# The side sums of layers 6 and 7 moved beside the low-rank mixture, and grouped-attention projections as three fp32r products

## The diff under test

The side sums of conditionings 6 and 7 leave the grouped stage. Each half of the low-rank stage now does two conditionings (four jobs of 24 background steps, not two). After every unit it takes 2 or 11 background steps, by the kind of unit, and 8 ahead of the half; before, it took 4 after every unit. The late factors are stored to DRAM and loaded again by the grouped stage. The grouped projections of the query, key and gate, save those of the first steps, are three fp32r products in place of one fp32 product: weights and x are each split in a high part and a rest by GpSimd, those of queries and keys head by head after the centring. The values' projection stays fp32. The diff cut to its core:

```diff
+LATE = 6, 7
@@ wkv_vector
+        if l == LATE[1]:
+            e.wait_ge(*k[f"late_stored{j % 2}"].at(16))
@@ wkv_finish
+    if l in LATE:
+        e.tensor_tensor(k.nb[j % 2][:, :], k.nb[j % 2][:, :], k.db[j % 2][:, :], ALU.mult).then_inc(k["late_factor"].up(), 1)
+    else:
+        e.tensor_tensor(k.factors[SLOT[l]][:, ct, :], k.nb[j % 2][:, :], k.db[j % 2][:, :], ALU.mult).then_inc(k["factor_ready"].up(), 1)
@@ class Lora
+    SIDE = 8, 2, 11
@@ lora_vector
-        background = wkv_vector(k, e, [(4 + h, 0), (4 + h, 1)])
+        background = wkv_vector(k, e, [(4 + 2 * h, 0), (4 + 2 * h, 1), (5 + 2 * h, 0), (5 + 2 * h, 1)], 2)
+        step(background, m.SIDE[0])
...
-            step(background, 4)
+            step(background, m.SIDE[1 + i])
@@ lora_scalar
-        background = wkv_scalar(k, e, [(4 + h, 0), (4 + h, 1)])
+        background = wkv_scalar(k, e, [(4 + 2 * h, 0), (4 + 2 * h, 1), (5 + 2 * h, 0), (5 + 2 * h, 1)])
...
-            if x:
-                step(background, 4)
+            step(background, m.SIDE[1 + units[x - 1][1]] if x else m.SIDE[0])
@@ grouped_vector, grouped_scalar: all steps of their background are gone
-    background = wkv_vector(k, e, [(6, 0), (6, 1), (7, 0), (7, 1)])
...
-    background = wkv_scalar(k, e, [(6, 0), (6, 1), (7, 0), (7, 1)], True)
@@ grouped_project
-    mm(e, bank[:, :], [(m.wqk[:, c, hd * D:(hd + 1) * D], k.XC[:, c, half(f % 2)]) for c in range(CT)]).then_inc(k["g_projected"].up(), 1)
+    if f < 2:
...
+        pairs = [(m.wqk[:, c, cols], k.XC[:, c, half(f)]) for c in range(CT)]
+    else:
+        e.wait_ge(*k["g_split_x"].at(2))
+        e.wait_ge(*k["g_split_qk"].at(5 * (f // 2 - 1) + j + 1))
+        pairs = grouped_split_pairs(k, m.wqs[f // 2 % 2], cols, f)
     bank = grouped_free(k, e, f, j)
+    mm(e, bank[:, :], pairs).then_inc(k["g_projected"].up(), 1)
@@ grouped_project_gate: the same, fp32 where f == 0
@@ new
+def grouped_split_weights(k, e, raw, parts, done):
+    e.tensor_copy(parts[0][:, :, :], raw[:, :, :]).then_inc(k["g_high"].up(), 1)
+    e.wait_ge(*k["g_high"].at(k["g_high"].total - k["g_high"].base))
+    e.tensor_tensor(parts[1][:, :, :], raw[:, :, :], parts[0][:, :, :], ALU.subtract).then_inc(k[done].up(), 1)
+
+def grouped_pool(k, e):
+    m, D = k.grouped, k.grouped.D
+    e.wait_ge(*k["g_projected"].at(3))
+    grouped_split_x(k, e, 1)
...
+    for g in range(m.KV):
+        e.wait_ge(*k["load_g_gates"].at(16 * (g + 1)))
+        if g > 1:
+            e.wait_ge(*k["g_gate"].at(8 * g - 8))
+        grouped_split_weights(k, e, m.wg, m.wgs[g % 2], "g_split_gates")
+        if not g:
+            grouped_split_x(k, e, 0)
+            continue
+        e.wait_ge(*k["g_centred"].at(g + 1))
...
+        for hd in (m.R, 0, 1, 2, 3):
+            cols = slice(hd * D, (hd + 1) * D)
+            grouped_split_weights(k, e, m.wqk[:, :, cols], [w[:, :, cols] for w in m.wqs[g % 2]], "g_split_qk")
```

More of the change, by code:

```diff
@@ L98, in __init__ @@
         self.db = [b(f"wkv_db{i}", [P, TOK]) for i in range(2)]
+        self.late = nc.dram_tensor("late_factors", [2, CT, P, TOK], F32).ap()
         self.high = self.base
@@ L225, in wkv_finish @@
     e.wait_ge(*k["wkv_num"].at(j + 1))
-    e.tensor_tensor(k.factors[SLOT[l]][:, ct, :], k.nb[j % 2][:, :], k.db[j % 2][:, :], ALU.mult).then_inc(k["factor_ready"].up(), 1)
+    if l in LATE:
+        e.tensor_tensor(k.nb[j % 2][:, :], k.nb[j % 2][:, :], k.db[j % 2][:, :], ALU.mult).then_inc(k["late_factor"].up(), 1)
+    else:
+        e.tensor_tensor(k.factors[SLOT[l]][:, ct, :], k.nb[j % 2][:, :], k.db[j % 2][:, :], ALU.mult).then_inc(k["factor_ready"].up(), 1)
 def wkv_exp(k, e, j):
@@ L278, in condition_vector @@
 def condition_vector(k, e, l, h):
-    e.wait_ge(*k["factor_ready"].at(2 * l))
+    if l in LATE:
+        e.wait_ge(*k[f"load_factor{l}"].at(16))
+    else:
+        e.wait_ge(*k["factor_ready"].at(2 * l))
     e.wait_ge(*k["sigmoid"].at(2 * l + h + 1))
@@ L1734, in lora_sync, with lora_late_sync, late_factor_sync @@
         e.dma_start(a[:, :, :], d[name]).then_inc(k["load_r_down"].up(16), 16)
+def lora_late_sync(k, e):
+    for l in LATE:
+        for ct in range(CT):
+            j = 2 * l + ct - 2
+            e.wait_ge(*k["late_factor"].at(j - 2 * LATE[0] + 3))
+            e.dma_start(k.late[l - LATE[0], ct], k.nb[j % 2][:, :]).then_inc(k[f"late_stored{j % 2}"].up(16), 16)
+def late_factor_sync(k, e, l):
+    e.dma_start(k.factors[SLOT[l]][:, :, :], k.late[l - LATE[0]].rearrange("c p t -> p c t")).then_inc(k[f"load_factor{l}"].up(16), 16)
 def lora_vector(k, e):
@@ L1998, in __init__ @@
         k.at(k.high)
-        self.wgv = b("g_wgv", [P, CT, (R + 1) * D])
+        self.wg, self.wv = b("g_wg", [P, CT, R * D]), b("g_wv", [P, CT, D])
         self.sq, self.turn = [b(f"g_sq{i}", [P, HALF]) for i in range(2)], [b(f"g_turn{i}", [P, HALF]) for i in range(2)]
@@ L2013, in __init__ @@
         self.end = k.base
+        k.at(k.low)
+        self.xs = [b(f"g_xs{i}", [P, CT, TOK], F32R) for i in range(2)]
+        self.wgs = [[b(f"g_wgs{j}{i}", [P, CT, R * D], F32R) for i in range(2)] for j in range(2)]
+        self.wqs = [[b(f"g_wqs{j}{i}", [P, CT, (R + 1) * D], F32R) for i in range(2)] for j in range(2)]
+        assert k.base <= k.high
 def both(a):
@@ L2051, in grouped_sync @@
         quantised_chunk(k, e, i)
+    for i in range(2):
+        e.wait_ge(*k[f"late_stored{i}"].at(32))
+    late_factor_sync(k, e, 6)
+    e.wait_ge(*k["conditioned"].at(10))
     for g in range(m.KV):
+        if g == 1:
+            late_factor_sync(k, e, 7)
         if g:
             grouped_swap_sync(k, e, 2 * g - 2)
+            if g > 1:
+                e.wait_ge(*k["g_split_qk"].at(5 * g - 5))
+            else:
+                grouped_swap_sync(k, e, 1)
+                e.wait_ge(*k["g_projected"].at(10))
+            e.dma_start(m.wqk[:, :, :], d["g_qk"][g]).then_inc(k["load_g_qk"].up(16), 16)
+            e.wait_ge(*k["g_split_gates"].at(g))
+            if g == 1:
+                e.wait_ge(*k["g_gate"].at(4))
+        e.dma_start(m.wg[:, :, :], d["g_gv"][g][:, :, 0:m.R * m.D]).then_inc(k["load_g_gates"].up(16), 16)
+        if g > 1:
             grouped_swap_sync(k, e, 2 * g - 1)
-            e.wait_ge(*k["g_projected"].at(10 * g))
-            e.dma_start(m.wqk[:, :, :], d["g_qk"][g]).then_inc(k["load_g_qk"].up(16), 16)
+        if g:
+            e.wait_ge(*k["g_value"].at(2 * g))
+        e.dma_start(m.wv[:, :, :], d["g_gv"][g][:, :, m.R * m.D:]).then_inc(k["load_g_values"].up(16), 16)
         if g > 1:
@@ L2061, in grouped_sync @@
             e.dma_start(m.wo[:, :, :], d["g_wo"][g - 1]).then_inc(k["load_g_wo"].up(16), 16)
-            e.wait_ge(*k["g_gate"].at(8 * g))
-        e.dma_start(m.wgv[:, :, :], d["g_gv"][g]).then_inc(k["load_g_gv"].up(16), 16)
-        if g:
             quantised_chunk(k, e, g + 1)
@@ L2253, in grouped_vector, with grouped_last_vector @@
                 quantised_greatest(k, e, (0, 1, 3, 5, 6).index(n))
[L2254 to L2259, removed]
+    grouped_last_vector(k, e)
+def grouped_last_vector(k, e):
     a = k.grouped.STEPS - 1
@@ L2294, in grouped_last_vector @@
     quantised_weights(k, e, 2)
-    run_out(background)
     arrive(k, e)
@@ L2396, in grouped_scalar @@
                 grouped_log(k, e, new)
-                if n % 2:
-                    step(background, 1)
                 grouped_root(k, e, new, 0, 2)
@@ L2416, in grouped_scalar @@
                 grouped_copy(k, e, new, s)
-            if new is not None and s < 6:
-                if n or s:
-                    step(background, 4 if n == 0 and s == 1 else 1 if s == 5 and n % 2 else 2)
     grouped_last_scalar(k, e)
-    run_out(background)
 def grouped_last_scalar(k, e):
@@ L2455, in grouped_free, with grouped_split_pairs @@
     return k.banks[x % 2]
+def grouped_split_pairs(k, weights, cols, f):
+    return split_pairs([[w[:, c, cols] for w in weights] for c in range(CT)], [[x[:, c, half(f % 2)] for x in k.grouped.xs] for c in range(CT)])
 def grouped_project(k, e, f, j):
@@ L2460, in grouped_project @@
     hd = j - 1 if j else m.R
-    conditioned(k, e, 4, f % 2)
-    e.wait_ge(*k["g_centred"].at(f // 2 + 1))
+    cols = slice(hd * D, (hd + 1) * D)
+    if f < 2:
+        conditioned(k, e, 4, f)
+        e.wait_ge(*k["g_centred"].at(1))
+        pairs = [(m.wqk[:, c, cols], k.XC[:, c, half(f)]) for c in range(CT)]
+    else:
+        e.wait_ge(*k["g_split_x"].at(2))
+        e.wait_ge(*k["g_split_qk"].at(5 * (f // 2 - 1) + j + 1))
+        pairs = grouped_split_pairs(k, m.wqs[f // 2 % 2], cols, f)
     bank = grouped_free(k, e, f, j)
-    mm(e, bank[:, :], [(m.wqk[:, c, hd * D:(hd + 1) * D], k.XC[:, c, half(f % 2)]) for c in range(CT)]).then_inc(k["g_projected"].up(), 1)
+    mm(e, bank[:, :], pairs).then_inc(k["g_projected"].up(), 1)
 def grouped_project_gate(k, e, f, i):
     m, D = k.grouped, k.grouped.D
-    e.wait_ge(*k["load_g_gv"].at(16 * (f // 2 + 1)))
+    cols = slice(i * D, (i + 1) * D)
```

(41 more changed lines are left out.)

## The computation

```python
def cond(r, k, v, w, u, time_emb):          # [8, 256, 256]; k and v are side inputs, r is x
    tf = sigmoid(sum(time_emb, -1))
    decay = exp(-exp(w)) * (0.5 + 0.5 * tf)
    ek = exp(minimum(k, 30.)); ekv = ek * v
    nf, df = scan(a * decay + ekv), scan(b * decay + ek)      # forwards in time
    nb, db = the same, backwards in time
    euk = exp(minimum(u + k, 30.))
    num, den = nf + nb - ekv + euk * v, df + db - ek + euk
    return sigmoid(r) * (num / maximum(den, 1e-8)) * (0.8 + 0.2 * tf)

# layer 1, feed-forward: per token two of 8 adapters of rank 32, mixed by the router
# layer 2, attention: 16 query heads, 4 key and value heads, D = 128, width 256
qkv = x @ w_qkv.T                            # queries, gates, keys, values
q, k = layernorm(q), layernorm(k); q, k = rope(q), rope(k)
out = softmax(q k / sqrt(D), causal) @ v
return (out * sigmoid(gate)) @ w_o.T
...
x = x + L1_ffn(cond2(x, ...)); x = x + L2_attn(cond(x, ...))
```

## The kernel as it stood

| | |
|---|---|
| median of three runs | 1616.33 us (1613.63 to 1619.97) |
| the profiled execution: its own time | 1614.88 us |
| span of the profiled execution | 1613.6 us |
| TensorE matmul busy | 1459.9 us (90%) |
| VectorE busy | 1202.7 us (75%) |
| ScalarE busy | 888.2 us (55%) |
| GpSimd busy | 372.1 us (23%) |
| granted TensorE clock, mean | 0.972 of full speed |

### One profiled run, no edit

How to read it: one execution, slowest core, us unless ns; L and a number is a source line. 1 busy time by engine, 2 the same in 40 slices (tenths; PEclk the granted TensorE clock), 3 DMA queues, 4 the chain that set the end, 5 groups by cost and what they waited for, 6 DMA issues and landing times.

```text
span 1613.6 us, 16568 instructions
## 1 busy us (share of the span) xinstructions
PE 1459.9 (90%) x5279; PEld 787.1 (49%) x5290; DVE 1202.7 (75%) x1962; ACT 888.2 (55%) x1602; POOL 372.1 (23%) x239
## 2 busy tenths in 40 slices
PE   5889999999899999988999999768887888999998
PEld 2444565586344444444555555333233333477776
DVE  7796785574566377598898988686999999656655
ACT  6455475465233033369787878577865533344443
POOL 1002332250111011000000000030589866023332
PEclk9999999999899999999999999988999999999999
DMA  4001981540400000212120213002000000111110
GB/s 137 1 1 68 345 307 58 123 62 1 157 0 0 17 0 1 80 56 56 43 65 22 79 21 103 22 1 85 0 1 1 0 1 0 56 44 50 51 45 27
DMA packets 45942, 88.18 MB, mean 55 GB/s; under 512 B 10208, under 2 KB 27552, under 8 KB 43552
## 3 DMA queue, kind: packets, MB, share of 16 engines
q1 hardware_dynamic: 40768, 61.42, 13.1%
q0 software_dynamic: 5088, 25.69, 4.5%
HBM read 70.44 MB, written 7.22 MB: 48 GB/s over the span
## 4 chain that ended last, share of the span: by engine, by line
PE 34%; DVE 9%; ACT 6%; issue 4%; POOL 4%; PEldq 0%; DMA 0%; POOLq 0%; DVEq 0%; SPq 0%; ACTq 0%; PEld 0%
PE bank L159 25%; PE bank L3288 3%; POOL s_bu L3183 3%; DVE s_bu L3003 2%; PE bank L2528 2%; PE bank L2504 1%; DVE s_bu L2998 1%; PE bank L3214 1%; DVE g_p L2175 1%; PE bank L2515 1%; DVE g_th L2194 1%; POOL q_t L2751 1%; ACT g_p L2341 0%; PE bank L2503 0%; PEldq L147 0%
## 5 line engine op out<-in xcount | busy, mean ns | idle before, releaser
L3183 POOL TENSOR_TENSOR s_bu<-s_rep,s_du 128x1024 f32<-128x1024 f32 x64 | 150.5, 2356 | 88.7 <-ACT s_rep L3051 52.7
L2998 DVE TENSOR_TENSOR_SCAN s_bu<-bank,s_bu 128x1024 f32<-128x1024 f32 x64 | 146.1, 2282 | 4.7 <-POOL s_bu L3183 2.9
L159 PE MATMUL bank<-e_xs,e_wsp 128*128 128x512 f32 x528 | 127.8, 391 | 0.7 <-issue 0.7
L3288 PE MATMUL bank<-s_bu,ident 128*128 128x512 f32 x256 | 123.0, 603 | 0.7 <-DVE s_dl L2955 0.2
L2751 POOL TENSOR_TENSOR q_t<-q_t,q_g 128x704 f32<-128x704 f32 x8 | 13.8, 1719 | 426.1 <-ACT q_t L2796 426.1
L3067 ACT ACTIVATE bank<-s_dl,s_an 128x510 f32<-128x510 f32 x128 | 82.8, 683 | 53.1 <-DVE s_bu L2998 53.1
L159 PEld LDWEIGHTS bank<-e_xs,e_wsp 128*128 128x128 f32 x528 | 99.1, 188 | 22.8 <-issue 1.9
L159 PE MATMUL bank<-r_am,r_b 128*128 128x512 f32 x240 | 106.0, 592 | 1.4 <-DVE r_am L1795 1.4
L1861 ACT ACTIVATE r_sl<-bank 128x512 f32<-128x512 f32 x28 | 16.7, 597 | 128.7 <-PE bank L159 128.7
L159 PE MATMUL bank<-conditioned,g_wqk 128*128 128x512 f32 x160 | 79.9, 625 | 8.0 <-ACT g_th L2366 7.8
L3398 DVE TENSOR_TENSOR e_s<-e_s,bank 128x512 f32<-128x512 f32 (+1 forms) x50 | 34.3, 686 | 68.8 <-ACT e_s L3530 68.8
(11 more groups left out here) (533 smaller groups left out, 3551.2 us busy)
## 6 DMA issues: line engine op xcount, KB each, us to landing
g_turn<-g_q SPq DMA_DIRECT2D x64, 128.0 KB, 2.3
e_wgu<-in_e_gu SPq DMA_DIRECT2D x22, 256.0 KB, 2.7
b_vw<-b_values SPq DMA_DIRECT2D x48, 64.0 KB, 3.4
e_wd<-in_e_down SPq DMA_DIRECT2D x22, 128.0 KB, 2.6
r_w<-in_r_w SPq DMA_DIRECT2D x3, 896.0 KB, 9.3
g_wqk<-in_g_qk SPq DMA_DIRECT2D x4, 640.0 KB, 4.2
g_wgv<-in_g_gv SPq DMA_DIRECT2D x4, 640.0 KB, 3.9
g_wo<-in_g_wo SPq DMA_DIRECT2D x4, 512.0 KB, 3.4
```

Of the source, the lines that this page charges most:

```text
L159: last = e.matmul(out, lhs, rhs, start=start and n == 0, stop=stop and n == len(pairs) - 1, skip_group_check=True)
L2998: e.tensor_tensor_scan(b, flat(k.pairs[n % 2][:, :, :]), b, 0.0, ALU.mult, ALU.add).then_inc(k["s_scanned"].up(), 1)
L3183: e.tensor_tensor(m.bu[n % m.NBU][:, :, :], m.rep[:, 2 * np:2 * np + 2, :], m.du[:, et, half(h)].unsqueeze(1).to_broadcast([P, 2, HALF]), ...
L3288: summed = e.matmul(banks[6][:, :], k.ident[:, :], m.bu[(n - 1) % m.NBU][:, i, :], start=np == 0 and i == 0, stop=np == m.NP - 1 and i == ...
```

## A guess before measuring

The prediction took TensorE to bound the steady grouped passes (busy 39.4 of 40 us). It summed 1616 - 24 (grouped stage) + 23 (low-rank stage) = 1615 us, likeliest no change, range 1598 to 1634 us.

## On the chip

Run time went up by 2.0%.

The changed kernel takes 1648.11 us (median of 4 runs, 1645.51 to 1652.61) against 1615.43 us before (1613.63 to 1619.97): a ratio of 1.0197, 95% interval 1.0168 to 1.0225. It is slower by about 32 us.

What follows compares the result with a forecast made beforehand.

Steps and rivals of the forecast that it cites:

- the size of the low-rank stage: Low-rank stage: background steps ahead of needed work at the ends of halves and ahead of the second half cost +23 us.
- The ends of the halves: Low-rank stage: extra VectorE steps ahead of the low sums end the first half about 11 us later, the second 8.
- The eight steps ahead of the second half: Low-rank stage, before its second half: these background steps cost 3 to 4 us more.
- 13 steps a pair of units about fill its gaps: Low-rank stage, between units: VectorE keeps pace with 13 background steps a pair, so TensorE hides them; no cost in the sum.
- The rival: Long waits lower the clock, ScalarE binds shortened passes: grouped stage -14 us, low-rank +30, 1632 us; slower by over 0.5%: 0.28.
- The grouped stage: Grouped stage: cheaper projections and the scans' leaving VectorE together give -24 us.
- the scans' leaving: Grouped stage: some 70 us of scans leave VectorE, mainly helping the first two passes, another 3 to 6 us gained.
- the products: Grouped stage: 58 projections as fp32r take 18 us of work off TensorE, up to 25 if records run closer.
- The price of a projection: Grouped stage, TensorE: four fp32 records, 1.77 us, become six fp32r records, 1.45 us, saving 0.32 us each.
- GpSimd's splits are off the path: Grouped stage: GpSimd's splitting of weights and x delays nothing, so it was given no cost.
- No change: Whole kernel: gain and loss nearly cancel at 1615 us; chance of staying within 0.5% 0.37.

## Looking back

### Why the prediction was wrong

**The main cause of the outcome.** The kernel is slower because the side sums that moved beside the low-rank mixture make TensorE wait there. The low-rank stage grew by 47.7 us (256.9 to 304.6) and the grouped stage gave back only 17.2. With the side sums moved and the products left fp32 the kernel took 1654.3 us against 1617.6, with the same low-rank stage (303.3 us). At the end of the first half it is the place of the steps and not their amount: with the last 20 steps of that half alone put behind the low sums the kernel took 1631.6 us, and the stage 287.1 us, at the same work on every engine. That is 17.5 of the 47.7 us. For the same waits at the end of the second half (9.8 us) the place is argued from this, and not tested.

**What failed: the size of the low-rank stage, +23 us forecast and +47.7 measured.** The place of the waits was forecast as it happened: the ends of a half are where VectorE's extra steps stand ahead of what TensorE needs. In idle time of TensorE the terms were:
- The ends of the halves, 11 and 8 us forecast, cost 12.2 and 9.8 us.
- The eight steps ahead of the second half, 3 to 4 us forecast, cost 3.5 us. The same steps ahead of the first half, left out of the sum, cost another 2.2.
- "13 steps a pair of units about fill its gaps": they nearly do. Three waits between units add up to 5.2 us, where two made 1.1 before.
- That is 31.7 us of idle time. The other 16.0 us are TensorE's own records at the lower granted clock, 263.8 us busy for 247.8 with the same products and a mean clock of 0.91 for 0.97. The prediction named this, but as a rival outside the sum. It is the largest single miss: the sum priced waits, and put the slow records behind them at nothing. The rival had the right mechanism and too small a price (1632 us against 1648).

The Trainium skill's page "TensorE: Matmul & The Clock Gate" (section "HAM oscillation — how this bites in real kernels") describes the same pattern, that a kernel pays for a wait a second time when the array comes back at 1.2 GHz. The trace agrees: 14 records take 8.90 us behind the wait of 6.92 us, at a mean granted clock of 0.70, and the next 14 of the same kind 6.17 us at 1.00.

**The grouped stage, -24 us forecast and -17.2 measured, came that near by luck: two misses of opposite sign.** The first is the scans' leaving. It was forecast at 3 to 6 us, mainly in the first two passes, and gave 13.2: with the side sums moved and the products left fp32 the stage took 356.5 us for 369.7. The way from the stage's start to its third pass was 6.7 us shorter, and the last five passes took 41.7 us each where they had taken 42.4 and 43.5 in turn, 5.6 us in all. TensorE's 98% busy in these five passes had hidden 3.0 us of small waits, none above 0.6 us, and with the scans gone there are none.

The second is the products, forecast at 18 us. They gave 4.1 on top of the move. The price of a projection was nearly right: in a pass without a centring, with nine projections, TensorE took 39.0 us for 41.7, which is 0.30 us a projection where 0.32 was forecast, and would make some 17 us for all 58. What failed is "GpSimd's splits are off the path". Where they run beside VectorE its products of two operands take up to 1.23 us for 0.69, TensorE waits 2.6 us behind them, and a pass with a centring takes 43.0 us and not 39.0; with GpSimd splitting only 16 of the 128 columns of a head for one group, that group's pass took 39.6 us for 42.9. Two such passes cost 8.1 of the 13.7 us that the last five passes would have gained. The way to the third pass took even 2.9 us more with the products than with the move alone. In its first pass no product had changed, and it was 3.5 us longer: there a product of VectorE took 2.64 us for 0.69 beside GpSimd's split of x, and TensorE waited 5.55 us where it had waited 2.5. That fits the same cause, but no run took this split out by itself.

The Trainium skill's page "SBUF — State Buffer" (section "Who interferes with whom") says that a VectorE instruction with two SBUF inputs contends with a GpSimd instruction that reads SBUF. The stretched 0.69 to 1.23 us products fit it. The same page of the Trainium skill has TensorE never wait for a port. That doesn't make the splits free here: TensorE waited for data that came late through VectorE and ScalarE.

**No change was held the likeliest** because two terms of about the same size, a gain of 24 us and a loss of 23, were set against each other. The slow records, left out of both, could only work against the change.

### What to carry to other kernels

Work that fills an engine's gaps has to be placed by what stands behind it: here the order at the end of a loop mattered more than the engine's mean load (VectorE had 75 us idle in the slow stage, and 20 steps put in another place won 17.5 us). A wait of TensorE is to be priced with the slow records behind it, here half as much again (31.7 us more of waits, 16.0 us of slow records). That share isn't fixed: with the same steps spread evenly over the units TensorE was idle for 52.9 us and not 40.8, and its records took no longer (262.8 us for 263.8). And an engine that splits operands for a faster product isn't free because it is idle: look at which two-operand work of VectorE it will run beside, and at which wait the faster product will expose.

### What the runs showed of the hardware that wasn't expected

GpSimd and VectorE slow each other. A cast of 128x256 on GpSimd took 0.85 us while VectorE was multiplying two operands and 0.39 us at the end of the same row of splits; VectorE's products of 128x512 took up to 1.23 us for 0.69. And the clock doesn't follow the length of a wait alone: a wait of 2.14 us in the first half of the low-rank stage was followed by eight records in 5.40 us, and one of 2.13 us at the same place of the second half by eight in 3.70; the granted clock was 0.67 in the one stretch and 1.00 in the other, and 1.00 ahead of both waits.
